# Two GpSimd tensor operations moved, statistics and ranks reordered in the gates phase of a graph network with a routed feed-forward

### What does this kernel compute?

```python
# x <- x + gnn(layernorm(x), adj)
x_conv = relu(bn2(conv17(relu(bn1(conv1(x))))) + x)       # "y" in the kernel
x_nmp  = (exp(-dist(x)) * adj) @ relu(x @ w_msg.T + b_msg) # "nmp"
gi, gh = concat(x_conv, x_nmp) @ w_ih.T + b_ih, x @ w_hh.T + b_hh
r, z   = sigmoid(gi_r + gh_r), sigmoid(gi_z + gh_z)
gru    = (1 - z) * tanh(gi_n + r * gh_n) + z * x
# x <- x + ffn(layernorm(x)): top 2 of 8 experts for each node
topk_probs, topk_idx = top_k(softmax(x @ router_w.T), 2)
out = sum_k gate_k * w2[e_k] @ (silu(w1[e_k] @ x) * (w3[e_k] @ x))
```

### What does the change do?

GpSimd's subtraction for `xn2l` (1.16 us) moves from behind the four scatters to the next step, behind the first scatter, and the subtraction for `dxn` (1.27 us) follows it; the second scatter comes next, then the variance and the power, and the last two scatters close the step. On VectorE `nbias`, `rhn` and `npre` open the step, then x2, `ysum`, the maxima and their indices, and the statistics of x2 come there, ahead of `yl`, no longer at the end; the rest of the routing is put in another order, and the scatters' slots are released after the gates' weights are written. TensorE multiplies for the ranks ahead of the products with y. ScalarE normalizes (`xn2`) ahead of the exponentials (`lexp`).

```diff
@@ -846,22 +846,23 @@
                             pool.indirect_dma_start(routed, bass.IndirectOffsetOnAxis(ap=slot[p][:, b:b + 1], axis=0),
                                                     rows[p][:, b, 0:ROW], None).then_inc(scattered[p], 16)
 
-                scatter(range(GB // 2))
+                scatter(range(0, 1))
+                if st.has(-4):
+                    r16 = rows[st.lane(-4, LANES)][:, :, XN:ROW].bitcast(F16)
+                    after(pool, xn2h_ready, g(-4) + 1)
+                    pool.tensor_tensor(r16[:, :, P:2 * P], xn2, r16[:, :, 0:P], ALU.subtract).then_inc(xn2l_ready, 1)
                 if st.has(-1):
                     after(pool, nn_ready, g(-1) + 1)
                     after(pool, zd_ready, g(-2) + 1)
                     pool.tensor_tensor(dxn, xT[st.lane(-1, LANES)], nn, ALU.subtract).then_inc(dxn_ready, 1)
-                scatter(range(GB // 2, GB))
-                if st.has(-3):
-                    r16 = rows[st.lane(-3, LANES)][:, :, XN:ROW].bitcast(F16)
-                    after(pool, xn2h_ready, g(-3) + 1)
-                    pool.tensor_tensor(r16[:, :, P:2 * P], xn2, r16[:, :, 0:P], ALU.subtract).then_inc(xn2l_ready, 1)
+                scatter(range(1, 2))
                 if st.has(-2):
                     p = st.side(-2)
                     after_apart(pool, ln2_stats, g(-2) + 1)
                     pool.tensor_scalar(varpb, mvb[p][:, :, 1], EPS, None, ALU.add).then_inc(ln2_var, 1)
                     after_apart(pool, ln2_var, g(-2) + 1)
                     pool.tensor_tensor(rstdb[p], varpb, half[:, :], ALU.pow).then_inc(ln2_power, 1)
+                scatter(range(2, 4))
 
             gates_loop(pool, gates_body, 0)
             for p in range(LANES):
@@ -968,12 +969,6 @@
                     act.activation(y, ysum, ACT.Relu, bias=coef[:, SH2:SH2 + 1])
                     after(act, gates_ps, g(-1) + 1)
                     act.activation(yh, ysum, ACT.Relu, bias=coef[:, SH2:SH2 + 1]).then_inc(yh_ready, 1)
-                if st.has(-4):
-                    after(act, lshift_ready, g(-4) + 1)
-                    after(act, slots_ready, g(-5) + 1)
-                    for b in range(GB):
-                        ins = act.activation(lexp[:, b, :], top[:, b, :], ACT.Exp, bias=negmax[:, b:b + 1])
-                    ins.then_inc(lexp_ready, 1)
                 if st.has(-3):
                     p = st.side(-3)
                     after(act, ln2_rstd, g(-3) + 1)
@@ -983,6 +978,12 @@
                     for b in range(GB):
                         ins = act.activation(xn2[:, b, :], r[:, b, X2:X2 + P], ACT.Identity, bias=nbias[p][:, b:b + 1], scale=rstdb[p][:, b:b + 1])
                     ins.then_inc(xn2_ready, 1)
+                if st.has(-4):
+                    after(act, lshift_ready, g(-4) + 1)
+                    after(act, slots_ready, g(-5) + 1)
+                    for b in range(GB):
+                        ins = act.activation(lexp[:, b, :], top[:, b, :], ACT.Exp, bias=negmax[:, b:b + 1])
+                    ins.then_inc(lexp_ready, 1)
                 if st.has(0):
                     after(act, hn_ps, g(0) + 1)
                     after(act, rhn_ready, g(-1) + 1)
@@ -1181,6 +1182,18 @@
                     ins.then_inc(pick_step, 1)
                     return g(-4) * PICK_STEPS + marks[0]
 
+                if st.has(-3):
+                    p = st.side(-3)
+                    after_apart(dve, ln2_power, g(-3) + 1)
+                    dve.scalar_tensor_tensor(out=nbias[p], in0=mvb[p][:, :, 0], scalar=-1.0, in1=rstdb[p], op0=ALU.mult, op1=ALU.mult).then_inc(ln2_rstd, 1)
+                if st.has(-1):
+                    after(dve, hn_ready, g(-1) + 1)
+                    after(dve, rt_ready, g(-1) + 1)
+                    after(dve, npre_ready, g(-2) + 1)
+                    dve.scalar_tensor_tensor(out=rhn, in0=rt, scalar=1.0, in1=hn, op0=ALU.add, op1=ALU.mult).then_inc(rhn_ready, 1)
+                    after(dve, rhn_ready, g(-1) + 1)
+                    after(dve, nn_ready, g(-2) + 1)
+                    dve.scalar_tensor_tensor(out=npre, in0=bank[3][:, :], scalar=1.0 / WS, in1=rhn, op0=ALU.mult, op1=ALU.add).then_inc(npre_ready, 1)
                 if st.has(-2):
                     l = st.lane(-2, LANES)
                     after(dve, gruT_ps, g(-2) + 1)
@@ -1189,14 +1202,6 @@
                     if at_end(st, 2 - NG):
                         dve.wait_ge(s_const, 4)
                     dve.tensor_tensor(rows[l][:, :, X2:X2 + P], graphs(bank[6][:, :]), xring[:, l, :, :], ALU.add).then_inc(x2_ready, 1)
-                if st.has(-1):
-                    after(dve, hn_ready, g(-1) + 1)
-                    after(dve, rt_ready, g(-1) + 1)
-                    after(dve, npre_ready, g(-2) + 1)
-                    dve.scalar_tensor_tensor(out=rhn, in0=rt, scalar=1.0, in1=hn, op0=ALU.add, op1=ALU.mult).then_inc(rhn_ready, 1)
-                    after(dve, rhn_ready, g(-1) + 1)
-                    after(dve, nn_ready, g(-2) + 1)
-                    dve.scalar_tensor_tensor(out=npre, in0=bank[3][:, :], scalar=1.0 / WS, in1=rhn, op0=ALU.mult, op1=ALU.add).then_inc(npre_ready, 1)
                 if st.has(0):
                     l = st.lane(0, LANES)
                     after(dve, conv2_ps, g(0) + 1)
@@ -1204,10 +1209,6 @@
                     after(dve, yh_ready, g(-1) + 1)
                     dve.scalar_tensor_tensor(out=ysum, in0=bank[0][:, :], scalar=coef[:, SC2:SC2 + 1], in1=xT[l],
                                              op0=ALU.mult, op1=ALU.add).then_inc(ysum_ready, 1)
-                if st.has(-3):
-                    p = st.side(-3)
-                    after_apart(dve, ln2_power, g(-3) + 1)
-                    dve.scalar_tensor_tensor(out=nbias[p], in0=mvb[p][:, :, 0], scalar=-1.0, in1=rstdb[p], op0=ALU.mult, op1=ALU.mult).then_inc(ln2_rstd, 1)
                 if st.has(-4):
                     logits = bank[7][:, 0:GB * NE].rearrange("p (b e) -> p b e", b=GB)
                     after_apart(dve, logits_ps, g(-4) + 1)
@@ -1215,65 +1216,66 @@
                         ins = dve.max(top[:, b, :], logits[:, b, :])
                     maxima = mark(ins)
                     after_apart(dve, pick_step, maxima)
-                    dve.tensor_scalar(negmax, top[:, :, 0], -1.0, None, ALU.mult).then_inc(lshift_ready, 1)
                     for b in range(GB):
                         ins = dve.max_index(topi[:, b, :], top[:, b, :], logits[:, b, :])
                     indices = mark(ins)
+                if st.has(-2):
+                    l, p = st.lane(-2, LANES), st.side(-2)
+                    r = rows[l]
+                    after_apart(dve, x2_ready, g(-2) + 1)
+                    after(dve, xn2_ready, g(-4) + 1)
+                    stats(lambda b: r[:, b, X2:X2 + P], bn6b, mvb[p], ln2_step, g(-2), ln2_stats)
                 if st.has(0):
                     after(dve, yh_ready, g(0) + 1)
                     after(dve, gates_ps, g(-1) + 1)
                     dve.tensor_tensor(yl, y, yh, ALU.subtract).then_inc(yl_ready, 1)
                 if st.has(-4):
                     p = st.side(-4)
+                    dve.tensor_scalar(negmax, top[:, :, 0], -1.0, None, ALU.mult).then_inc(lshift_ready, 1)
                     after_apart(dve, pick_step, indices)
                     for k in range(TOPK):
                         ins = dve.tensor_tensor(picks[p][:, :, k, :], enum[:, :].unsqueeze(1).to_broadcast([P, GB, NE]),
                                                 topi[:, :, k:k + 1].to_broadcast([P, GB, NE]), ALU.is_equal)
                     ins.then_inc(picks_ready, 1)
-                    after_apart(dve, lexp_ready, g(-4) + 1)
-                    summed = mark(dve.tensor_reduce(lsum, lexp, AX.X, ALU.add))
                 if st.has(-1):
                     after(dve, dxn_ready, g(-1) + 1)
                     after(dve, zt_ready, g(-1) + 1)
                     dve.scalar_tensor_tensor(out=zd, in0=zt, scalar=1.0, in1=dxn, op0=ALU.add, op1=ALU.mult).then_inc(zd_ready, 1)
-                if st.has(-4):
-                    after_apart(dve, pick_step, summed)
-                    second_added = mark(dve.scalar_tensor_tensor(out=den, in0=lsum, scalar=1e-9, in1=lexp[:, :, 1], op0=ALU.mult, op1=ALU.add))
                 if st.has(-1):
                     after(dve, zd_ready, g(-1) + 1)
                     after(dve, gruT_ps, g(-2) + 1)
                     dve.scalar_tensor_tensor(out=gru, in0=zd, scalar=0.5, in1=nn, op0=ALU.mult, op1=ALU.add).then_inc(gru_ready, 1)
                 if st.has(-4):
                     p, r = st.side(-4), rows[st.lane(-4, LANES)]
+                    after_apart(dve, picks_ready, g(-4) + 1)
+                    counted = mark(dve.tensor_reduce(pickedsum, picks[p].rearrange("p b k e -> p k e b"), AX.X, ALU.add))
+                    after_apart(dve, lexp_ready, g(-4) + 1)
```

(43 more changed lines are left out.)

### Where does the old version spend its time?

One profiled execution on the slowest core, in us unless ns is written; L12 is line 12 of the kernel. 1 busy time (PEld: TensorE's weight loads), 2 busy tenths in 40 slices (PEclk: granted clock), 3 DMA queues, 4 the chain that ended last, 5 costly groups with the idle time before them and its releaser, 6 DMA issues.

```text
span 1272.8 us, 37021 instructions
## 1 busy us (share of the span) xinstructions
PE 1105.0 (87%) x9558; PEld 820.3 (64%) x9559; DVE 977.9 (77%) x3404; ACT 755.6 (59%) x1784; POOL 687.8 (54%) x761
## 2 busy tenths in 40 slices
PE   4999999889999888889788648999999769999994
PEld 2777777657845545445444335788888658888884
DVE  4688888676548898899998853788888648888884
ACT  2788888684346665665656533566666436666663
POOL 4154555204415676666766761566666526666665
PEclk9999999998999899898999858999999979999998
DMA  6966666453656656556564137988878535555452
GB/s 169 251 208 204 220 194 206 164 124 106 193 191 174 170 158 178 170 166 182 161 173 136 47 108 181 207 198 221 220 197 215 126 88 118 129 131 125 115 137 61
DMA packets 288539, 207.55 MB, mean 163 GB/s; under 512 B 149959, under 2 KB 265138, under 8 KB 288466
## 3 DMA queue, kind: packets, MB, share of 16 engines
q1 hardware_dynamic: 270962, 161.52, 47.8%
q0 software_dynamic: 17504, 45.13, 11.5%
HBM read 94.56 MB, written 88.67 MB: 144 GB/s over the span
## 4 chain that ended last, share of the span: by engine, by line
PE 56%; issue 13%; DVE 11%; DMA 8%; POOL 7%; ACT 2%; SPq 2%; DVEq 0%; POOLq 0%; ACTq 0%
PE bank L1626 7%; PE bank L1628 6%; PE bank L1627 6%; DMA routed<-work,spare 4%; PE bank L1641 3%; PE bank L1640 3%; PE bank L1642 3%; PE bank L1448 3%; POOL routed L846 2%; PE bank L1520 2%; PE bank L1522 2%; PE bank L1521 2%; PE bank L1416 2%; PE bank L1435 2%; PE bank L1431 2%
## 5 line engine op out<-in xcount | busy, mean ns | idle before, releaser
L1003 ACT ACTIVATE slots<-bank 128x256 f32<-128x256 f32 x426 | 163.3, 383 | 209.4 <-PE bank L1628 198.3
L1322 DVE SCALAR_TENSOR_TENSOR slots<-bank,slots 128x256 f32<-128x256 f32 x426 | 178.7, 420 | 112.6 <-ACT slots L1003 105.0
L1626 PE MATMUL bank<-slots,spectral 128*128 128x256 f16 x852 | 237.2, 278 | 32.1 <-DMA slots<-joined 15.8
L1627 PE MATMUL bank<-slots,spectral 128*128 128x256 f16 x852 | 236.4, 277 | 0.0
L1628 PE MATMUL bank<-slots,work 128*128 128x256 f16 x852 | 236.4, 277 | 0.0
L880 POOL DMA_INDIRECT joined<-work,slots x142 | 141.2, 994 | 119.3 <-issue 71.2
L880 POOL DMA_INDIRECT out_dram<-work,slots x142 | 141.3, 995 | 102.6 <-issue 57.5
L1008 ACT ACTIVATE slots<-slots 128x256 f16<-128x256 f32 x426 | 174.3, 409 | 6.6 <-DVE slots L1322 6.6
L1328 DVE TENSOR_TENSOR slots<-slots 128x256 f16<-128x256 f32 x426 | 176.5, 414 | 2.0 <-issue 2.0
L1640 PE MATMUL bank<-spectral,slots 128*128 x852 | 153.1, 220 | 8.0 <-DVE work L1343 8.0
L846 POOL DMA_INDIRECT routed<-work,spare x128 | 139.4, 1089 | 33.0 <-issue 32.8
(11 more groups left out here) (259 smaller groups left out, 2943.7 us busy)
## 6 DMA issues: line engine op xcount, KB each, us to landing
saved_states<-slots SPq DMA_DIRECT2D x32, 768.0 KB, 4.7
slots<-saved_states SPq DMA_DIRECT2D x32, 768.0 KB, 4.6
work<-routed SPq DMA_DIRECT2D x71, 260.0 KB
xring<-in_x_dram SPq DMA_DIRECT2D x64, 256.0 KB, 2.9
work<-joined SPq DMA_DIRECT2D x71, 130.0 KB
conv_spectrum<-xring SPq DMA_DIRECT2D x33, 256.0 KB, 2.3
work<-in_adj_dram SPq DMA_DIRECT2D x32, 256.0 KB, 3.6
work<-conv_spectrum SPq DMA_DIRECT2D x32, 256.0 KB
```

What stands on the lines that cost most here:

```text
L1003: act.activation(act1[c], h1_of(st, 0, c), ACT.Silu, scale=1.0 / WS).then_inc(act1_ready, 1)
L1322: dve.scalar_tensor_tensor(out=hid[c], in0=h3_of(st, off, c), scalar=1.0 / WS, in1=act1[c], op0=ALU.mult, op1=ALU.mult).then_inc(hid_ready, 1)
L1626: pe.matmul(o, hi[:, at], xh, start=True, stop=False)
L1627: pe.matmul(o, hi[:, at], xl, start=False, stop=False)
```

### How long did it take before?

| what | before |
|---|---|
| time, median of 3 | 1267.15 us |
| profiled execution, own time | 1274.59 us |
| its span | 1272.8 us |
| mean granted TensorE clock | 0.948 |
| 364 to 724 us (gates): TensorE busy | 312.70 of 360 us |
| the same: VectorE busy | 314.30 us |
| the same: ScalarE busy | 214.51 us |
| the same: GpSimd busy | 234.70 us |
| sum x2 (L1191) idle for the scatters to land | 11.7 us, 11 times |
| products with y (L1520) idle for `yl` (L1225) | 37.9 us |

### What happened to the run time?

Change in run time: -3.9%.

The changed kernel takes 1218.76 us (median of 4 runs, 1212.99 to 1223.14) against 1267.14 us; the ratio is 0.961, 95% interval 0.958 to 0.964. About 48 us are gone. They left the gates phase: from the first sum x2 to the last, 31 steps on, 365.4 us became 317.9 us (368.89 to 734.33 before, 367.46 to 685.40 after, by the starts of that instruction). Over 19 steps in the middle the mean distance from x2 to x2 fell from 12.10 to 10.41 us. The two traced executions lie further apart than the medians, 1272.8 against 1216.4 us of span, as the traced one of the kernel before ran 7.4 us above its median; of these 56.4 us 47.5 lie in this phase and 7.5 behind its last x2, almost all of it in code that the change leaves alone.

A forecast was written before the change was run, and what follows sets the result against it. It took a loop through GpSimd and the scatters, about 12.1 us a step, as the bound; 12.4 to 12.8 us after adds 7 to 17 us over 24 steps, missing stalls return 8 us: 1272 us, range 1240 to 1290 us.

The forecast's parts named there:

- The loop: Gates phase, changed kernel: x2, statistics, power, third and fourth scatter, landing, closing in one step; claimed 12.4 us a step.
- 5.2 us to the landing: Last term of the loop's sum: from the fourth scatter's issue to its landing, taken from 5.05 and 5.19 us before.
- That is not on the loop that sets the step: Claim that VectorE's stalls beside GpSimd's subtractions, about 2 us of its step, lie off the loop through GpSimd and scatters.
- The way to the other side: Strongest contrary case: last scatter lands in about 4 us, VectorE binds at about 11.3 us a step, 1238 us; faster: 0.34.
- The waits of variance and power for VectorE: On GpSimd: if variance and power have to wait for `yl`, the one-step loop takes 12.8 us instead of 12.4 us.

### Why was the prediction wrong?

The forecast was 1272 us and slower; the measured time is 1218.8 us.

**The loop was seen rightly, one of its terms was not.** The forecast said that statistics and power in the same step as x2, ahead of the last two scatters, close a loop from x2 over statistics, power and fourth scatter to the next x2, and summed 12.4 us for it. That loop does set the step of the changed kernel, at 10.56 us in the step looked at. Its terms, forecast and measured: x2 to statistics 2.7 and 2.38 us; statistics 1.4 and 1.38; to the power 0.6 and 0.88; the power and the way to the third scatter 1.24 and 1.68; to the fourth scatter 1.29 and 1.40; landing, from the issue of the fourth scatter to the next x2, 5.2 and 2.84. All but the last add up to 7.2 us in the forecast and 7.7 us in the run.

**The step that failed is "5.2 us to the landing".** In the kernel before, x2 followed the issue of the fourth scatter by 5.05 and 5.19 us, and these were taken for the time that a scatter needs. They were mostly the time that it stood behind a load of 768 KB of saved states, which SyncE issues when `dxn` is done; GpSimd made `dxn` right ahead of the last two scatters. For 2.5 us all the traffic was the load's and none the scatters'. The change puts `dxn` ahead of the second scatter, and statistics and power between it and the last two; the load's last piece is through before a packet of these two moves, and the last packet of the fourth scatter falls from 4.20 to 2.06 us after its issue.

**Main cause.** The change moves the last two scatters clear of the states load, which shortens the landing from 5.2 to 2.8 us, in a loop that closes in one step; and it takes VectorE's stalls away, so that nothing else binds above this loop. The distance from x2 to x2 falls from 12.10 to 10.41 us. One wait that undoes the first of these shows its part: with the states load, and the two transposes behind it on SyncE, held back until the power, beside the last two scatters, and all else as changed, the kernel takes 1266.6 us, the x2 spacing is 12.61 us, and nothing of the 48 us is left. With the old landing, then, the forecast's sum (12.4 us, or 12.8 us with the waits for VectorE) does come out. TensorE's clock does not explain it: steps of that kernel with no stretch at 1.2 GHz, the lower of the two levels, are 12.56 us long.

**"That is not on the loop that sets the step", of VectorE's stalls, was wrong as well.** In the kernel before, the loop ran over two steps, and x2 waited for the scatters in every second one only; a whole step of VectorE, stalls included, lay in the loop between x2 and the statistics. Once the landing is short, VectorE's stalls bind next. Two runs show it. The kernel before, with its states load issued only after the next x2, has the fourth scatter's last packet at 2.62 us and still takes 1255.5 us, with steps of 11.81 us in which VectorE is busy for about 11.0. The changed kernel with GpSimd's two subtractions in their old places takes 1238.1 us. Neither half brings the 48 us alone: the late load gives the kernel before 12 us, the missing stalls give nothing while the load lies beside the last two scatters, and the subtractions' places are worth 19 us when the loop is short.

**The way to the other side** was named, with a landing of 4 us and 1238 us. The mechanism was right and its size was not: the landing went to 2.8 us, and VectorE, freed of 2.44 us of stalls a step, did not bind at 11.3 us as assumed: it is busy for about 9.0 us of a step (172.89 of the 200 us from 440 to 640).

**The waits of variance and power for VectorE** (12.8 us instead of 12.4 us) came true: the variance takes 0.49 us against 0.23, the power 1.48 us in every step looked at, where it took 1.04 us in half of the steps before. Here GpSimd's operations are the ones that stretch, beside `yl` and other operations of VectorE on SBUF, the reverse of the stalls before.

That the ranks come ahead of the products with y is not seen in the time: put back behind them, the kernel takes 1226.0 us with a ratio to before of 0.960 to 0.972, which holds the 0.961 of the changed kernel. In the kernel before VectorE did wait for the ranks, 4.9 us from 440 to 620 us; what their move alone is worth there was not tried. What the subtractions' move alone would give with the statistics left at the end is not settled: in the two runs that tried it, 1261.9 and 1245.3 us, a small operation on SBUF ran into the subtractions again and stood 2.74 and 1.65 us.

### What carries over to other kernels?

A time from issue to landing is not a property of the transfer: before it goes into a sum, look at what the other queues issue in the same microseconds, and what releases that. When an operation is moved, follow its semaphore to everything that it releases, a large load above all, and see beside what that will now run. And when two bounds lie close (here 12.1 us a step for the loop and 11.8 us for VectorE with its stalls), price a change that lifts both by the third bound, not by either part.

### What did the runs show of the hardware?

A scatter of 133 KB (128 rows of 1040 bytes) has its last packet 2.06 us after its issue when no large load is issued near it, and 3.9 to 5.1 us after it when a load of 768 KB was issued between about 0.2 us behind it and 1.4 us ahead of it. The two do not share the engines evenly: the scatter's first packet moved when 110 or 104 of the load's 128 pieces had started. One operation of 128x4 on VectorE with two inputs in SBUF took 2.74 us, about as long as both of GpSimd's subtractions beside it (1.17 and 1.27 us), against 0.16 us alone; operations of 128x512 that read PSUM kept their 0.69 to 0.74 us beside the same subtractions.
